# Column sums of the keys: from VectorE reductions to row sums of the ScalarE activations

## The diff under test

The activation that writes a chunk of kT also gives out the sum of each row, through `accum_out`, into one column of ksum. The four VectorE reductions of each batch, their semaphore `ksum_done` and the wait of a kT slot on it are gone. The first activation of a batch waits until the batch before has read ksum; `ksd` waits for the eight activations of its batch.

```diff
                     if n >= KT_SLOTS:
                         act.wait_ge(kr_pe, n - KT_SLOTS + 1)
-                        act.wait_ge(ksum_done, (n - KT_SLOTS) // 2 + 1)
-                    hi(kT[:, n % KT_SLOTS, :], bankA[c % 2], ACT.Relu, bias=bf_col[:, 0:1]).then_inc(kT_done, 1)
+                    if c == 0:
+                        act.wait_ge(ks_done, b)
+                    hi(kT[:, n % KT_SLOTS, :], bankA[c % 2], ACT.Relu, bias=bf_col[:, 0:1], accum_out=ksum[:, c:c + 1]).then_inc(kT_done, 1)
...
-                def column_sums(i):
-                    n = CH * b + 2 * i
-                    dve.wait_ge(kT_done, n + 2)
-                    if i == 0:
-                        dve.wait_ge(ks_done, b)
-                    dve.tensor_reduce(ksum[:, 2 * i:2 * i + 2], kT[:, n % KT_SLOTS:n % KT_SLOTS + 2, :], AX_X, ALU.add).then_inc(ksum_done, 1)
-
...
                     if cur and c:
                         key_lo(c - 1)
-                    if cur and c % 2 and (c < CH // 2 or b == B - 1):
-                        column_sums(c // 2)
...
-                if b < B - 1:
-                    for i in range(CH // 4, CH // 2):
-                        column_sums(i)
                 if cur:
-                    dve.wait_ge(ksum_done, CH // 2 * (b + 1))
+                    dve.wait_ge(kT_done, CH * (b + 1))
                     dve.wait_ge(n_pe, b)
                     dve.tensor_tensor(ksd[:, :, :], con("mask").rearrange("p (c h) -> p c h", h=QUAD),
                                       ksum[:, :, None].broadcast_to([P, CH, QUAD]), ALU.mult).then_inc(ks_done, 1)
```

More of the change, by code:

```diff
@@ L264, in program @@
             sem(n) for n in ("kT_pe", "kT_done", "kr_pe", "k_h", "k_l", "q_pe", "q_done", "g_pe", "g_done", "m_pe", "m_first", "m_second"))
-        ksum_done, ks_done, n_pe, n_step, qn_done, o_pe, zT_done = (
-            sem(n) for n in ("ksum_done", "ks_done", "n_pe", "n_step", "qn_done", "o_pe", "zT_done"))
+        ks_done, n_pe, n_step, qn_done, o_pe, zT_done = (
+            sem(n) for n in ("ks_done", "n_pe", "n_step", "qn_done", "o_pe", "zT_done"))
         z_pe, c_pe, st_step, ln_step, x1_done, route, exp_done, table = (
```

## The computation

```python
q, k, v = split(x @ W_qkv)                    # 16 heads of 64
q, k = relu(q @ W_f + b_f), relu(k @ W_f + b_f)
kv = einsum('bhnd,bhne->bhde', k, v)
out = einsum('bhnd,bhde->bhne', q, kv)
k_sum = k.sum(axis=2)                         # over the 512 tokens
normalizer = einsum('bhnd,bhd->bhn', q, k_sum)
out = out / (normalizer[..., None] + 1e-06)
x = layernorm(x + out @ W_out + b_out)
x = layernorm(x + experts(x))
```

## The kernel as it stood

| | before |
|---|---|
| time, median of 3 runs | 445.35 us |
| span of the profiled execution | 443.0 us |
| TensorE matmul busy (PE) | 416.4 us, 94% |
| VectorE busy (DVE) | 330.5 us, 75% |
| ScalarE busy (ACT) | 275.3 us, 62% |
| column sums on VectorE, x32 | 38.1 us, 1208 ns each |
| Relu activations into kT, x64 | 44.0 us, 688 ns each |
| PE's share of the chain that ended last | 85% |
| VectorE's share of that chain | 6% |

### Its profile

How to read it: one execution, slowest core, us unless ns; L and a number is a source line. 1 busy time by engine, 2 the same in 40 slices (tenths; PEclk the granted TensorE clock), 3 DMA queues, 4 the chain that set the end, 5 groups by cost and what they waited for, 6 DMA issues and landing times.

```text
span 443.0 us, 8811 instructions
## 1 busy us (share of the span) xinstructions
PE 416.4 (94%) x2724; PEld 332.3 (75%) x2724; DVE 330.5 (75%) x953; ACT 275.3 (62%) x554; POOL 162.7 (37%) x165
## 2 busy tenths in 40 slices
PE   7899999999999999999999989999999999999930
PEld 6777677677677677677677556599999999999920
DVE  3676988979978979979979997776674334477783
ACT  4855667667667667667667647278555655556555
POOL 3001002332332332331331320266777655555540
PEclk9999999999999999999999999999999999999985
DMA  8990520600600600500500470798998998498353
GB/s 219 323 220 18 168 72 12 190 26 14 191 24 13 191 26 13 191 24 14 169 24 14 121 249 14 225 352 276 246 283 272 322 302 241 154 382 288 122 159 104
DMA packets 44549, 69.42 MB, mean 157 GB/s; under 512 B 6791, under 2 KB 27788, under 8 KB 44376
## 3 DMA queue, kind: packets, MB, share of 16 engines
q1 hardware_dynamic: 35528, 58.26, 43.0%
q0 software_dynamic: 4544, 8.54, 5.6%
q10 hardware_dynamic: 4432, 2.07, 1.6%
HBM read 51.89 MB, written 18.40 MB: 159 GB/s over the span
## 4 chain that ended last, share of the span: by engine, by line
PE 85%; DVE 6%; issue 3%; DMA 2%; ACT 2%; POOL 1%; ACTq 0%; POOLq 0%; SPq 0%; DVEq 0%
PE psO L608 11%; PE psA L500 11%; PE psA L501 10%; PE psA L502 10%; PE psG L738 9%; PE psA L587 5%; PE psS L738 5%; PE psG L500 4%; PE psA L655 3%; PE psG L630 3%; PE psG L501 3%; PE psG L502 3%; PE psG L599 2%; PE psO L546 1%; PE psG L708 1%
## 5 line engine op out<-in xcount | busy, mean ns | idle before, releaser
L458 POOL DMA_INDIRECT expert_rows<-rows,pos x64 | 61.9, 968 | 95.0 <-PE psA L502 60.6
L483 POOL DMA_INDIRECT expert_results<-q_act,kT x56 | 55.5, 991 | 33.3 <-DVE q_act L1301 22.2
L763 ACT ACTIVATE kT<-psA,bf_col 128x512 f32<-128x512 f32 x64 | 44.0, 688 | 35.1 <-PE psA L502 34.7
L608 PE MATMUL psO<-qn,mixed 128*128 128x512 f32 x128 | 64.4, 594 | 0.0
L763 ACT ACTIVATE q_act<-psA,bf_col 128x512 f32<-128x512 f32 x64 | 44.1, 689 | 23.6 <-PE psA L502 23.1
L938 DVE TENSOR_TENSOR k_lo<-psA,k_hi 128x512 fp32r<-128x512 f32 x64 | 43.9, 687 | 16.3 <-ACT k_hi L763 15.7
L738 PE MATMUL psG<-x_raw,q_act 128*128 x384 | 46.9, 275 | 0.2
L738 PEld LDWEIGHTS psG<-x_raw,q_act 128*128 128x128 f32 x384 | 44.9, 192 | 0.6 <-issue 0.6
L587 PEld LDWEIGHTS psA<-cst,kT 128*128 128x128 f32 x256 | 31.2, 140 | 16.9 <-issue 5.6
L763 ACT ACTIVATE k_hi<-psA 128x512 fp32r<-128x512 f32 x64 | 38.1, 595 | 6.4 <-PE psA L587 6.1
L500 PE MATMUL psA<-xT_hi,wk_hi 128*128 128x512 f32 x64 | 41.2, 644 | 0.7 <-DVE wk_lo L938 0.7
(11 more groups left out here) (219 smaller groups left out, 1053.8 us busy)
## 6 DMA issues: line engine op xcount, KB each, us to landing
k_hi<-expert_weights SPq DMA_DIRECT2D x15, 578.0 KB, 5.4
k_lo<-expert_weights SPq DMA_DIRECT2D x15, 578.0 KB
w_more<-expert_weights SPq DMA_DIRECT2D x9, 578.0 KB, 6.1
expert_weights<-w_more SPq DMA_DIRECT2D x8, 512.0 KB, 2.9
kT<-expert_rows SPq DMA_DIRECT2D x28, 132.0 KB, 3.9
bc<-normalisers SPq DMA_DIRECT2D x14, 256.0 KB, 3.9
gm<-normalisers SPq DMA_DIRECT2D x14, 256.0 KB, 4.5
w_raw<-w SPq DMA_DIRECT2D x8, 256.0 KB, 3.4
```

The source lines that it names most:

```text
L458: pool.indirect_dma_start(xs, bass.IndirectOffsetOnAxis(ap=pos_2[o % 2][:, j, k:k + 1], axis=0), rows_2[o % 2][:, j, k, :], None).then_inc ...
L483: pool.indirect_dma_start(ys, bass.IndirectOffsetOnAxis(ap=xrow[r][:, c, D:D + 1].bitcast(I32), axis=0), yrow[u][:, c, :], None, bounds_ch ...
L608: mm(psO[:, :], mixed[:, c, :], qn[:, c % 4, :], start=c == 0, stop=c == CH - 1).then_inc(o_pe, 1)
L763: return act.activation(out_, in_, func, **kw)
```

## On the chip

The kernel now needs 0.58% less time.

The kernel after the change takes 442.71 us (median of 15 runs, 441.91 to 445.31) against 445.54 us for the kernel before, run beside it; the ratio is 0.9942, 95% interval 0.9929 to 0.9955, so 2.6 us are gained, between 2.0 and 3.2.

What follows compares the result with a forecast made beforehand. TensorE was taken to set the pace in middle batches, VectorE's queue in the last. From 445.35 us, minus 2.6 (last batch), plus 0.7 (first batch), came 443.45 us; predicted 443.4 us, 442.0 to 445.3 in 8 of 10 cases.

Steps and rivals of the forecast that it cites:

- The main cause: Key stage of the last batch: VectorE sets the pace there, its column sums sharing the queue with the key splits.
- The forecast gain of 2.6 us for this batch: Last batch: 2.4 us back in the key stage, 0.2 us more where the fourth sum held up the last split.
- The bound used: Last batch's key stage cannot fall below TensorE's own pace, 2.73 us less than its 15.60 us.
- That the middle batches would gain and lose nothing: Middle batches: TensorE sets the pace, column sums cost nothing, and slack swallows the added accumulator read.
- The added accumulator read: ScalarE reads its accumulator out after each of 64 activations, delaying the finished key chunk's signal; estimated 0.2 us.
- The slack of 0.4 us: Middle batch: last chunk done at 155.10, its transposes start at 155.51, so 0.4 us swallows the read.
- the cost in the first batch: First batch has no slack, TensorE waiting 0.93 us for the last kT; three to four reads cost 0.7 us.
- the experts' stage would move earlier as a whole: Experts' stage follows the last batch's chain of waits and should move earlier as a whole; no separate size given.
- The strongest way to a slower kernel: Reads of 0.6 us overrun seven batches' slack (2.8 us), cost 2.4 us in the first: about 448 us; slower 0.10.

## Review

### Why the prediction was right, and where its sum was not

The prediction was 443.4 us, in a range of 442.0 to 445.3; measured were 442.71 us.

**The main cause was the one forecast.** In the last batch alone, all four column sums and the experts' block table stand in VectorE's queue between the splits of the keys that TensorE waits for, and VectorE sets the pace there. With the column sums taken off VectorE in that batch alone, the kernel took 441.87 us against 445.41; with them taken off in the other seven and left in the last, 444.90. The forecast gain of 2.6 us for this batch, 2.4 in the key stage and 0.2 behind it, was measured as 2.50, 2.25 in the key stage and 0.25 behind it (the time from the `norms` matmuls of the batch before to its own, 35.83 us before and 33.33 after). With two of the four sums merely moved behind the key loop, still on VectorE, it was 34.70. The bound used, that the batch cannot fall below TensorE's own pace, also held: a middle batch takes 33.30 us.

**That the middle batches would gain and lose nothing** held on both sides. TensorE is at work throughout in them, so VectorE's relief bought nothing there. The added accumulator read, put at 0.2 us without a row to go by, is 0.19 us long, but 0.1 us of it lies ahead of the recorded end of its activation, so that in a middle batch the last chunk came 0.09 us later, 0.32 us ahead of its transposes. The slack of 0.4 us that the prediction counted was in part in use: the load of these transposes' weights already waited 0.31 us for the chunk before the change, and 0.40 us after it, while the transposes themselves started on time. From batch 0's norms to batch 6's, 199.54 us before and 199.52 us with reads in batches 1 to 7.

**The step that was mis-sized is the cost in the first batch.** The prediction put 0.7 us on it, three to four reads of 0.2 us in a chain that TensorE waits for. The reads alone cost 0.34 us, as each delays its chunk by half of what was assumed: the seventh activation followed the sixth, the eighth the seventh, and the last transposes the eighth, each 0.09 us later than before (2.06, 1.66 and 0.86 us against 1.97, 1.57 and 0.77). What the prediction left out is the clock. In the profiled execution TensorE stood idle for 0.67 and then 1.02 us in batch 0, instead of 0.49 and 0.93, and the granted clock read 0.55 to 0.60 for the next 4 us, a mixture of its levels of 1.2 and 2.4 GHz; that cost 1.68 us more. With the gaps filled by matmuls of zeros the clock read 1.00 in the one execution traced, which does not show that the filling is the reason. It did not decide the outcome: the median with the gaps filled was 442.60 us. The Trainium skill, "TensorE: Matmul & The Clock Gate", section "What's actually happening", says that the throttled state is the default and that activity releases the throttle; this trace agrees, in that the clock of 0.55 came right after the longer gaps.

**The step that failed is that the experts' stage would move earlier as a whole and nothing else would happen behind it.** Up to the last expert matmul it did: 156.16 us before and 156.18 after from the last batch's norms. After it the kernel took 17.9 us instead of 18.8, a gain of 0.9 us that the prediction did not have. The timelines of before and after at the last fetch of the experts' rows (start us, us, instruction, wait), before first:

```profile
429.44 0.80 SPq L437 DMA_DIRECT2D vo<-expert_results  x2
...
433.68 0.72 POOL L491 TENSOR_TENSOR vo<-vo 128x256 f32<-128x256 f32 x1 [5.49 <-DMA vo<-expert_results]
```

```profile
429.02 0.81 SPq L437 DMA_DIRECT2D vo<-expert_results  x2
...
432.36 0.72 POOL L491 TENSOR_TENSOR vo<-vo 128x256 f32<-128x256 f32 x1 [4.59 <-DMA vo<-expert_results]
```

The same transfer, issued after the same work, reached GpSimd 4.24 us after its issue before the change and 3.34 us after it. All of the difference between the ends is in this time: without it they are 14.5 to 14.6 us in all eight kernels traced. In the trace before, a packet of code lies within this transfer, in the one after it does not, and the same held in all eight traces: long end with the packet, short end without. In the three with it, all but the last few packets of the transfer had ended some 3.0 us after its issue, and these few followed one behind the other until 3.6 to 3.8 us; after the change everything had ended at 2.9 us. That fits a code packet that holds up a part of the transfer, but it is a coincidence in eight of eight, not a proof. Forty empty instructions on VectorE, meant to move the packet, left it where it was, and the time too (445.55 us), but no trace shows that they ran. The Trainium skill, "Runtime: NRT & Kernel Launch", section "Instruction fetch mechanics", says that an engine's sequencer fetches the next page of its code over a DMA queue of its own while it runs the current one. The traces fit this in that the packet stood elsewhere in the five kernels in which ScalarE has more instructions and VectorE fewer. With the sums taken off VectorE in the last batch alone, ScalarE has eight instructions more and VectorE four fewer, and the packet came 6.3 us after the transfer's issue instead of 2.2. Which engine's code it carries, and how it holds the transfer up, stays open.

So that the total came out near is in part luck, as the two unforeseen terms, the clock and the shorter end, stand against each other: in the profiled executions batch 7 gave 2.50 us and the end 0.9, and batch 0 took 0.34, or 2.0 where the clock fell. Without a fall of the clock that makes 3.1 us, with one 1.4; the measured 2.6 us, from the ratio, lie between.

The strongest way to a slower kernel, a read of 0.6 us that overruns the slack of seven batches, did not come, since the read took 0.19 us and the batches from the second to the seventh lost nothing.

### What to carry to other kernels

Price work on an engine that is not the bottleneck by the one stage in which the bottleneck waits for it: here an eighth of the removed instructions carried all of the gain inside the batches, and the bound was that stage at the pace of its neighbours. Here, moving a reduction into the engine that already passes over the data was free where the consumer had slack (six batches) and cost 0.34 us where it had none (the first batch), besides what a fall of the clock adds. Keep such a change to the batch that needs it: with ScalarE's sums in the last batch alone, or everywhere but in the first, the kernel took 441.9 and 441.7 us against 442.7 with them in every batch, a difference near the spread of the runs for the first of them.

### What the runs showed of the hardware

A ScalarE activation with an accumulator output is two instructions, the activation at its old 687 ns and a read of 0.19 to 0.23 us, and the signal to the waiting engines follows the second. The read starts 0.1 us ahead of the recorded end of the activation, and a chunk was delayed by 0.09 us. In both traces with gaps of TensorE of 0.67 and 1.02 us the granted clock fell right after them, to 0.55 and 0.60 over 4 us after the change; in the five traces with gaps of 0.49 and 0.92 to 0.93 us it did not fall there. Where the border lies was not measured, and not every execution of the changed kernel need have had the fall. The last transfer of 256 KB reached GpSimd 4.1 to 4.3 us after its issue in the three kernels whose traces show a packet of code beside it, and 3.3 to 3.6 us after it in the five whose traces show none.
